# Beginning the experts' weight loads from GpSimd's queue instead of the sync engine's

### What is the reference?

```python
x = x + o @ w_o + b_o                      # after 16-head softmax attention
h = _layernorm(x, ln2_g, ln2_b).reshape(B * S, D)
logits = h @ gate_w + gate_b
topv, topi = jax.lax.top_k(logits, 2)      # 8 experts, D = 128, DFF = 512
gw = jax.nn.softmax(topv, axis=-1)
ew = jnp.sum(jax.nn.one_hot(topi, E) * gw[..., None], axis=1)
hid = jax.nn.relu(jnp.einsum('td,edf->etf', h, W1) + b1[:, None, :])
out_e = jnp.einsum('etf,efd->etd', hid, W2) + b2[:, None, :]
moe = jnp.einsum('etd,te->td', out_e, ew)
...
x = x + s * g                              # g = silu(x + moe)
```

### Which lines change?

The function that waits for the owner and for a free buffer, reads the expert's number into a register and begins the two transfers is moved out of the sync engine's program and takes the engine as an argument. GpSimd calls it at the stage LOAD_EXPERT, in its walk of the same plan; the sync engine skips that stage. Waits, buffers, semaphores and the plan are as before.

```diff
+        def load_expert(engine, n):
+            b, i = n // SLOTS, n % SLOTS
+            at, _, before = WEIGHTS_IN[n]
+            engine.wait_ge(owner_ready, b + 1)
+            if before >= 0:
+                engine.wait_ge(freed["y_ready"], SLOT_PAIRS * (before // SLOTS) + before % SLOTS // 2 + 1)
+            elif at >= W_BUFS:
+                engine.wait_ge(e_used, UNITS * TILES)
+            e = engine.value_load(owner[0:1, b % 2, i:i + 1], min_val=0, max_val=EXPERTS - 1)
+            engine.dma_start(w1_buf[at][:, :], w1_dram[bass.ds(e * D, D), :]).then_inc(w_loaded[at], 16)
+            engine.dma_start(w2_buf[at][:, :, :], w2_dram[bass.ds(e, 1)].rearrange("a p c d -> p (a c) d"))\
+                .then_inc(w_loaded[at], 16)
...
         @block.sync
...
-            def load_expert(n):
...
-                elif stage == LOAD_EXPERT:
-                    load_expert(i)
...
         @block.gpsimd
...
+                elif stage == LOAD_EXPERT:
+                    load_expert(pool, i)
                 elif stage == SCATTER:
                     scatter(i, j)
```

### What does the profiler show before the change?

One profiled execution on the slowest core, in us unless ns is written; L12 is line 12 of the kernel. 1 busy time (PEld: TensorE's weight loads), 2 busy tenths in 40 slices (PEclk: granted clock), 3 DMA queues, 4 the chain that ended last, 5 costly groups with the idle time before them and its releaser, 6 DMA issues.

```text
span 1586.3 us, 25556 instructions
## 1 busy us (share of the span) xinstructions
PE 1279.6 (81%) x7825; PEld 596.9 (38%) x7825; DVE 923.4 (58%) x3169; ACT 1011.0 (64%) x2117; POOL 553.5 (35%) x683
## 2 busy tenths in 40 slices
PE   3168878889988979978898979988999999567980
PEld 2011212123444434423344434433444445356760
DVE  7345655458765554589765554589545453863544
ACT  0168776886676858856676758866888887213440
POOL 5100103013523252345423252345422223664446
PEclk9569887888999989978999989988999999758995
DMA  1410022100223333110323233110322322034521
GB/s 40 120 53 26 8 65 73 33 14 18 90 67 96 94 109 95 55 47 20 100 67 97 85 112 95 55 47 22 105 80 80 83 66 72 24 98 126 153 63 37
DMA packets 139388, 110.70 MB, mean 70 GB/s; under 512 B 13891, under 2 KB 119284, under 8 KB 139252
## 3 DMA queue, kind: packets, MB, share of 16 engines
q1 hardware_dynamic: 135156, 100.67, 22.4%
q0 software_dynamic: 4096, 8.40, 1.7%
HBM read 79.00 MB, written 29.62 MB: 68 GB/s over the span
## 4 chain that ended last, share of the span: by engine, by line
PE 48%; DVE 18%; ACT 14%; issue 8%; POOL 6%; SPq 4%; DMA 3%; POOLq 0%; DVEq 0%; ACTq 0%
PE psum L1365 44%; ACT ebuf L876 6%; DVE diff L1183 6%; ACT diff L891 5%; SPq L590 2%; ACT hid L908 2%; POOL parts L784 1%; POOL z_rows L758 1%; POOL y_rows L769 1%; PE psum L1443 1%; DVE acc L1351 1%; POOL qk_r L798 1%; POOL parts L802 1%; DMA w_buf<-in_L_ffn_W_dram 1%; DMA qs<-mrows 1%
## 5 line engine op out<-in xcount | busy, mean ns | idle before, releaser
L876 ACT ACTIVATE ebuf<-psum 128x512 f32<-128x512 f32 x1024 | 553.5, 613 | 110.3 <-PE psum L1365 107.1
L1183 DVE CUSTOM_DVE_ANT_0 diff<-psum,diff 128x512 f32<-128x512 f32 x512 | 332.9, 688 | 337.0 <-PE psum L1365 196.0
L891 ACT ACTIVATE diff<-psum 128x1024 f32<-128x1024 f32 x256 | 265.3, 1036 | 117.7 <-PE psum L1365 99.0
L1365 PE MATMUL psum<-ks,qs 48*128 48x512 bf16 x1024 | 230.8, 422 | 84.1 <-DMA ks<-kd_parts 28.9
L1365 PE MATMUL psum<-ebuf,vbuf 128*32 128x512 f32 x2048 | 297.1, 661 | 0.6 <-ACT ebuf L876 0.6
L1365 PE MATMUL psum<-qs,ks 51*128 51x512 bf16 x1024 | 257.7, 406 | 42.3 <-ACT ebuf L876 36.1
L778 POOL COPY vbuf<-v_all 128x64 f32<-128x64 f32 x64 | 13.0, 235 | 408.2 <-ACT ot L887 408.2
L822 POOL TENSOR_TENSOR prod<-prod 128x512 f32<-128x512 f32 x32 | 40.7, 1273 | 320.7 <-DVE prod L1050 320.5
L1365 PEld LDWEIGHTS psum<-ks,qs 48*128 48x128 bf16 x1024 | 52.4, 95 | 260.2 <-issue 96.0
L1365 PEld LDWEIGHTS psum<-qs,ks 51*128 51x128 bf16 x1024 | 65.4, 95 | 217.3 <-ACT ebuf L876 148.4
L908 ACT ACTIVATE hid<-psum,b_tile 128x128 f32<-128x128 f32 x368 | 105.1, 379 | 49.8 <-PE psum L1365 49.6
(11 more groups left out here) (250 smaller groups left out, 1844.6 us busy)
## 6 DMA issues: line engine op xcount, KB each, us to landing
w_buf<-in_L_ffn_W_dram SPq DMA_DIRECT2D x160, 256.0 KB
qk_parts<-parts SPq DMA_DIRECT2D x96, 128.0 KB, 2.4
qs<-qk_parts SPq DMA_DIRECT2D x64, 96.0 KB, 2.3
ks<-qk_parts SPq DMA_DIRECT2D x64, 96.0 KB, 2.2
ebuf<-in_L_ffn_W_dram SPq DMA_DIRECT2D x24, 256.0 KB, 3.6
rows_in<-z_rows SPq DMA_DIRECT2D x44, 128.0 KB, 2.2
y_rows_dram<-rows_out SPq DMA_DIRECT2D x44, 128.0 KB, 1.8
kd_parts<-parts SPq DMA_DIRECT2D x24, 128.0 KB, 2.4
```

What stands on the lines that cost most here:

```text
L876: act.activation(ebuf[:, g % 2, 2 * half + hd, :], score[n % SCORE_BANKS][:, :], ACT.Exp, scale=ATT_SCALE).then_inc(exp_done, 1)
L891: act.activation(diff[:, :, :], bank[:, 0:2 * HALF].rearrange("p (a n) -> p a n", a=2), ACT.Relu)\
L1183: ins = nc.vector.tensor_tensor_reduce(diff[:, hd, :], bank[:, hd * HALF:(hd + 1) * HALF], diff[:, hd, :], 1.0, LOWEST, ALU.add, ALU.max, ...
L1365: return pe.matmul(dst, lhsT, rhs, start=first, stop=last, **kw)
```

### How long did it take before?

| | |
|---|---|
| time, median of 3 runs | 1593.87 us (1587.13 to 1594.99) |
| profiled execution: time, span | 1588.01 us, 1586.3 us |
| PE (TensorE matmul) busy | 1279.6 us, 81% |
| ACT (ScalarE) busy | 1011.0 us, 64% |
| DVE (VectorE) busy | 923.4 us, 58% |
| POOL (GpSimd) busy | 553.5 us, 35% |
| mean granted TensorE clock | 0.891 of full speed |
| DMA on the queue kind hardware_dynamic | 100.67 MB, 22.4% of 16 engines' span |
| DMA on the queue kind software_dynamic | 8.40 MB, 1.7% |

### What was expected?

The prediction priced the change on GpSimd's in-order queue and at the batch starts: 1594 + 26 (last batch's start) + 18 (other starts) + 8 (later loads) - 3 (freer sync queue) = 1643 us, 8 times in 10 between 1612 and 1695.

### Did it help?

The kernel now needs 3.2% more time.

The changed kernel takes 1643.53 us (median of 4 runs, 1631.51 to 1652.36) against 1594.14 us before; the ratio is 1.0315, 95% interval 1.0239 to 1.0391. It is slower by 49 us. The profiled execution after took 1647.46 us with a span of 1645.9 us, so the two traces compared here lie 59.6 us apart, 10 us more than the medians.

What follows compares the result with a forecast made beforehand.

Steps and rivals of the forecast that it cites:

- The start of the last batch: Last batch's scatters on GpSimd start later by 5.5 us for the owner and 21 us for loads: 26 us, all on the path.
- 5.5 for the owner: Last batch: scatters began at 1408.91, the first load, marking owner_ready, only at 1414.42, so scatters start 5.5 us later.
- seven loads at 3.0: Last batch: seven loads ahead of the scatters on GpSimd, estimated at 3.0 us per expert, delay them 21 us.
- a scatter's 1.26 us for each begin: On GpSimd, each of an expert's two transfers taken at 1.26 us, plus 0.5 us for the register.
- The starts of batches 0 to 2: Three first batch starts: 6 us counted of the 12.5 us left after slack in each, 18 us in all.
- The delay of the scatters: Batches 0 to 2: scatters start 7.5 + 3 x 3.0 = 16.5 us later on GpSimd.
- 4 us of slack and half of the rest absorbed: Batches 0 to 2: TensorE takes rows_in with 4 us of slack; the scores pipeline's other work leaves 6 of 12.5 us.
- The 76 later loads on GpSimd: Later loads cost GpSimd about 3 us each, some just ahead of products TensorE waits for; counted as 8 us.
- The sync queue made freer: Moving the loads off the sync engine's queue was taken to give back 3 us.
- The rival path to no change: GpSimd begins transfers in well under 1 us, its slack absorbs first batches' stalls: about 1593 us; within 0.5% given 0.04.

### Why the prediction's time was right and most of its terms were not

The prediction gave 1643 us, between 1612 and 1695, and the kernel took 1643.5. The main cause is the one it named: the first loads of a batch, three or seven, stand ahead of the sixteen scatters in GpSimd's in-order queue, with the wait for owner_ready in front of them. With these 16 loads alone on GpSimd the kernel took 1646.6 us against 1592.2; with only the other 76 there it took 1576.1; with all 92 on GpSimd but these 16 behind the scatters, 1580.9. So the cause was foreseen, but that the sum came out so close was luck: errors cancelled. Term by term, from the two traces, which lie 59.6 us apart where the medians lie 49 apart (a start is the time from VectorE's h2T copy of a batch to TensorE's first transpose of its scattered rows; the experts' time runs from there to the first gather):

- The start of the last batch, forecast at 26 us all on the path (5.5 for the owner, 21 for seven loads at 3.0): measured 21.5, from 46.0 to 67.5 us. The path was right. The owner cost 3.6 us. A load costs 1.83 us of the queue there once the first is through, 14.6 us for the seven, not 3.0 each: its two begins are 0.54 and 0.75 us, and some 0.5 lies between two loads, where the register is read. I had taken a scatter's 1.26 us for each begin. What I had missed is that three products of the previous batch's final stage, 4.1 us, stand between the loads and the scatters and were pushed onto the path.
- The starts of batches 0 to 2, forecast at 18 us after a slack of 4 us and some absorption: measured 11.6, 13.0 and 13.7, together 38.3. The delay of the scatters was well judged, 16.5 us forecast and 13.0, 15.8 and 15.4 measured. The step that failed is what was taken off it, 4 us of slack and half of the rest absorbed. The slack was read at the consumer of the scattered rows, but the first victim was another: the sum num of the linear branch stands behind twelve scatters in GpSimd's queue, and had 2.1 us of slack in the kernel before; in batch 0 VectorE waited 10.23 us for it and TensorE 9.52 us for VectorE. Of each delay only 1.4 to 2.8 us was absorbed. Keeping the waits alone on GpSimd, with the sync engine beginning all loads, made the four starts 29.0 us longer, so about half of their 59.8 us is the wait for the owner with what it carries, and half the begins.
- The 76 later loads on GpSimd, forecast at 8 us: measured 29.1, of them 25.9 in the last batch. With these loads on the sync engine and the first ones on GpSimd, the last batch's experts took 108.4 us; with these alone on GpSimd, 130.7. Four times there two loads, 3.2 us from the first begin to the end of the last, stand between the sum hret and the products pv of the linear branch, and TensorE waits 14.1 us for pv in all; its granted clock over the expert part is 0.89 in place of 0.97 and its busy time 108.1 us in place of 95.8, for the same matmuls. 14 and 12 make the 26. In batch 2, where scores keep TensorE at work, the same loads cost 3.2 us; in batches 0 and 1 what they cost stands within the gain below.
- The sync queue made freer, forecast to give back 3 us: measured 31.4. Twice in each of batches 0 and 1 the weights stood behind twelve writes of the next batch's parts in the sync queue; TensorE waited 4 to 5 us each time, and its clock was at 0.91 in the stretch around it. This was to be seen in the trace before, 18.5 us of waits for w_buf in all, and the prediction passed over it. With only the eight loads of these four places on GpSimd the kernel took 1568.7 us against 1593.8, so three quarters of this gain (23.4 us) need nothing of the change's cost. Most of the rest, 6.9 us in the kernel before, was TensorE waiting for a multiplication of VectorE that ran into a product of GpSimd, 2.1 us in place of 0.34; with the later loads on GpSimd that product came later and the two no longer met. The prediction had no such term.

Together the forecast had 26 + 18 + 8 - 3 = 49, and the traces have 21.5 + 38.3 + 29.1 - 31.4 + 2.1 = 59.6. The rival path to no change, that a begin costs GpSimd well under 1 us, was met in its condition (0.54 and 0.75 us) and not in its result, as the first starts absorbed only 1.4 to 2.8 us of 13 to 16.

The Trainium skill, in "DMA: Bandwidth & Descriptors" under "SWDGE vs HWDGE vs iDMA", says that for a transfer begun on GpSimd that engine's own cores compute the descriptors, where the sync engine has hardware for it. The traces agree: the same begins are 0.36 and 0.38 us of the sync queue and no engine's time before, and 0.54 and 0.75 us of GpSimd's busy time after. The Trainium skill, in "Perfetto Trace Analysis" under "DMA Instruction — SWDGE (GPSIMD)", adds that the recorded end is that of the descriptors, not of the data. The traces agree: the records end after 0.75 us, the median to landing is 3.5 us.

What stays open: how much of the 12 us of busy time that come with the lower clock in the last batch belongs to the waits. With all loads on GpSimd and the first ones behind the scatters TensorE waited 14.6 us for pv there, but its busy time was only about 100 us at a granted clock of 0.95, and the kernels that begin these loads on the sync engine lie between 96 and 99 us at 0.97 to 0.95. Open too is why the medians differ by 10 us less than the two profiled executions (the changed kernel's runs spread over 21 us, those of the kernel before over 8).

### What carries over to other kernels?

When work moves to another in-order queue, read from that queue what stands behind it at each place, and follow the first victim there, which need not be the consumer that one has in mind; its slack is the one that counts. Look as well at what stood behind the work in the queue that it leaves. Here both effects were tens of microseconds of opposite sign, and separating them gave a kernel 25 us faster than before: eight loads moved in place of 92.

### What did the hardware show that was not expected?

From one load to the next GpSimd takes 1.83 us in the changed kernel's last batch, where it had stood idle before the first, but 1.27 to 1.36 us behind the sixteen scatters. The timeline of the kernel with the loads behind the scatters:

```profile
1400.82 0.61 POOL L588 DMA_DIRECT2D w_buf<-in_L_ffn_W_dram  x1
1401.40 0.82 POOL L589 DMA_DIRECT2D w_buf<-in_L_ffn_W_dram  x1
1402.18 0.57 POOL L588 DMA_DIRECT2D w_buf<-in_L_ffn_W_dram  x1
1402.71 0.79 POOL L589 DMA_DIRECT2D w_buf<-in_L_ffn_W_dram  x1
1403.45 0.57 POOL L588 DMA_DIRECT2D w_buf<-in_L_ffn_W_dram  x1
```

There is no idle time between them, where the changed kernel has 0.47 to 0.50 us ahead of the last batch's scatters. It looks as if the register reads ran ahead while the engine was at its scatters; that was not tested by itself.

The second thing is how a product of GpSimd can hold a small operation of VectorE. Four multiplications of VectorE make the input of the next batch's projections (xh). In the timelines of VectorE and GpSimd of the kernel before they take 2.86 us, in those of the changed kernel 1.11:

```profile
466.92 2.86 DVE L1027 TENSOR_SCALAR xh<-xin,mv,r 128x128 f32<-128x128 f32 x4
467.24 1.95 POOL L814 TENSOR_TENSOR pv<-pqk,v_t 128x1024 f32<-128x1024 f32 x1
```

```profile
478.54 1.11 DVE L1027 TENSOR_SCALAR xh<-xin,mv,r 128x128 f32<-128x128 f32 x4
482.13 1.95 POOL L812 TENSOR_TENSOR pv<-pqk,v_t 128x1024 f32<-128x1024 f32 x1
```

The second of the four runs from 467.17 to 469.27 us, 2.10 us in place of 0.34, and ends just after GpSimd's product. This happens four times in batches 0 and 1 in each of the four kernels in which the sync engine begins the later loads there, all or all but eight of them, and never in the four in which GpSimd begins them and two loads stand ahead of the product. TensorE waits 1.72 us for it each time in the kernel before. GpSimd's begins run over the four multiplications in the changed kernel (from 477.17 to 480.34) and do not lengthen them. The two were not moved against each other by themselves, so this rests on the eight traces.

The same bytes also became fewer packets. In the page before, hardware_dynamic has 135156 packets and after 73332, so the 184 transfers of 256 KB were 336 packets each on average; software_dynamic went from 4096 to 18816, 80 each. The engines' share for all of it fell only from 24.1% to 22.2%, and for the loads into ebuf the median time to landing went from 3.6 to 3.8 us; for those into w_buf the page before gives none.
